# Joining the sums of the normed x in batch 7, and four small columns, on GpSimd in place of VectorE

## The chip, the cores and the metric

The kernel runs on one core of a Trainium2 chip. Its engines are TensorE (PE in the rows), VectorE (DVE), ScalarE (ACT), GpSimd (POOL) and SyncE (SP), which issues most DMAs. Each engine works through its own list of instructions in the order in which the program gives them, and engines meet at semaphores. The metric is the device time of one execution in microseconds (us).

## The reference

The input x has 8 batches of 512 tokens with 128 features. In short, with the parts that matter here:

```
xn = layernorm(x)
s  = attention block(xn)                      # linear attention, layernorm, gated FFN, layernorm
gf = global_net(mean over the tokens of xn)   # three small layers: gelu, gelu, sigmoid
out = xn
for _ in range(3):
    tf  = coupling_net(out)                   # four layers per token: gelu x3, sigmoid
    c   = 0.1 + adaptive_range * (0.7 * gf + 0.3 * tf - 0.5) * 2
    out = out + c * twist(out)
y = x + s * silu(out)
```

The mean over the tokens is one vector of 128 features for each batch. It enters the global net, and the net's result `gf` enters every step of the coupling.

## The kernel before

The work is written out by hand, engine by engine, with semaphores between them. It falls into three stages.

The first stage is a loop over the 8 batches. GpSimd norms x (`norm_x`), TensorE turns it and projects it to q, k, v and to the first layer of the coupling net, in tiles of 128 tokens, ScalarE and VectorE make the features (`kf` is VectorE's, `pq` a copy by ScalarE), and TensorE sums k and v over the tokens (`sum_kv`, L1145). VectorE copies that sum (`copy_kv`, L710), divides the attention by its denominator (`attend`, L726) and takes moments of the result for the second layernorm (L642, L653). From the moments GpSimd makes mean and reciprocal deviation (`rstd_of(1, b)`: L269, L270, L271, L282). Batches 0 to 4 of the normed result `x1n` are made by ScalarE, 5 to 7 by GpSimd (`norm_x1`, L302). GpSimd multiplies them by a row (`scale_x1`, L310), and it negates half of a twisted copy of xn (`negate_twisted`, L316). GpSimd's loop runs to iteration 9, two beyond the last batch, since `rstd_of(1, b - 2)` lags by two.

The normed x is turned into a high and a low part for an exact product, `xT_hi` by ScalarE and `xT_lo` by VectorE. Both instructions also add up their elements over the 512 tokens, into `sum_hi` and `sum_lo` (together `sums`), one column for each batch. Joined, `ctx_sum` is the sum over the tokens that the global net begins with. Semaphore `ctx_ready` tells TensorE of it.

The second stage is the coupling net, for 4 pairs of batches and 3 cycles. TensorE and ScalarE take turns, layer by layer. It begins on TensorE with the first product of the global net, and the wait for `ctx_ready` stands in front of that product:

```
            pe.wait_ge(small_loaded, 16)
            global_layer(0)
            pe.wait_ge(kf_ready, NTILE)
            layer_1(0)
            numerator(BATCHES - 1)
            global_layer(1)
```

The third stage is the gated FFN with the second layernorm, and the stores.

Four small columns of constants (`half_b4`, `half_gb3`, two columns of `gain`) are made from the loaded column block `col`; `cols_ready` tells ScalarE of them, which waits for it ahead of its first step of the global net.

Of the kernel before, what the change touches and what calls it, by code (L numbers as in the profile page):

```python
# [25 lines left out]
ALU = mybir.AluOpType  # L26
# [3 lines left out]
BATCHES, SEQ, D = 8, 512, 128  # L30
# [15 lines left out]
BASE_COUPLING, W_GLOBAL, W_TOKEN = 0.1, 0.7, 0.3  # L46
BLK = D // 4
OFFSET = 0.25
# [5 lines left out]
COL = {name: i for i, name in enumerate(COLS)}  # L54
# [6 lines left out]
def gated_block(nc, x, w_first, w_small, w_ffn, w_down, cols, rows, out):  # L61
# [3 lines left out]
    with ExitStack() as ctx:  # L65
        def sb(name, shape, dt=F32):
            return ctx.enter_context(nc.sbuf_tensor(name, shape, dt))

        def sem(name):
            return ctx.enter_context(nc.semaphore(name))  # L70
# [6 lines left out]
        col = sb("col", [P, len(COLS)])  # L77
# [8 lines left out]
        half_b4 = sb("half_b4", [P, 1])  # L86
        half_gb3 = sb("half_gb3", [P, 1])
        gain = sb("gain", [P, 2])
# [37 lines left out]
        def in_pq(at, n):  # L126
# [17 lines left out]
        sums, ctx_sum = sb("sums", [P, 2, BATCHES]), sb("ctx_sum", [P, BATCHES])  # L144
        sum_hi, sum_lo = sums[:, 0], sums[:, 1]
# [31 lines left out]
        down_loaded, cols_loaded, rows_loaded = sem("down_loaded"), sem("cols_loaded"), sem("rows_loaded")  # L177
# [5 lines left out]
        ffn_hi_ready, pool_const, cols_ready, consts_ready = sem("ffn_hi_ready"), sem("pool_const"), sem("cols_ready"), sem("consts_ready")  # L183
        warm_ready, nm0_ready, xT0_ps, xT0_hi_ready, sums_ready, std0_ready = [
            sem(n) for n in ("warm_ready", "nm0_ready", "xT0_ps", "xT0_hi_ready", "sums_ready", "std0_ready")]
# [8 lines left out]
        xT_ps, xT_hi_ready, xT_lo_ready = sem("xT_ps"), sem("xT_hi_ready"), sem("xT_lo_ready")  # L194
# [5 lines left out]
        ctx_ready, gf_ps, gf_act, base_ready = sem("ctx_ready"), sem("gf_ps"), sem("gf_act"), sem("base_ready")  # L200
# [56 lines left out]
        def _(pool):  # L257
            steps = [0]

            def link(ins):  # L260

                steps[0] += 1
                ins.then_inc(pool_step, 1)
                pool.wait_ge(pool_step, steps[0])

            def power(i, b):

                pool.wait_ge(mv_ready[i], b + 1)
                pool.tensor_scalar(nm[i][:, b], mv[i][:, b, :, 0], -1.0, 0.0, ALU.mult, ALU.add)  # L269
                link(pool.tensor_scalar(ve[i][:, b], mv[i][:, b, :, 1], 1.0, LN_EPS, ALU.mult, ALU.add))  # L270
                return pool.tensor_tensor(rstd[i][:, b], ve[i][:, b], minus_half[:], ALU.pow)  # L271

            def norm_x(b):
                link(power(0, b))
                for t in range(TILES):
                    last = pool.tensor_scalar(xn_tok[:, b, t], x_tok[:, b, t], nm[0][:, b, t:t + 1],  # L276
                                              rstd[0][:, b, t:t + 1], ALU.add, ALU.mult)
                last.then_inc(xn_ready, 1)

            def rstd_of(i, b):  # L280
                link(power(i, b))
                pool.tensor_tensor(nmr[i][:, b], nm[i][:, b], rstd[i][:, b], ALU.mult).then_inc(rstd_ready[i], 1)  # L282
# [7 lines left out]
            def add_rows_to(b, tiles):  # L290

                ts = slice(tiles[0], tiles[-1] + 1)
                return pool.tensor_tensor(yb[b % 2][:, ts], yb[b % 2][:, ts], x_tok[:, b, ts], ALU.add)

            def norm_x1(b):

                pool.wait_ge(rstd_ready[1], b + 1)
                pool.wait_ge(x1n_ready, b)
                pool.wait_ge(x1T_ps, b - 1)
                pool.wait_ge(x1g_ready, b - 1)  # L300
                for t in range(TILES):
                    last = pool.tensor_scalar(x1n[:, b % 2, t], u1[:, b % 2, t], nm[1][:, b, t:t + 1],  # L302
                                              rstd[1][:, b, t:t + 1], ALU.add, ALU.mult)
                last.then_inc(x1n_ready, 1)
# [8 lines left out]
            def negate_twisted(b):  # L313
                pool.wait_ge(blocks_moved[b], 32)
                middle = tx_tok[:, b, :, BLK:3 * BLK]
                pool.tensor_scalar(middle, middle, -1.0, 0.0, ALU.mult, ALU.add).then_inc(tx_ready, 1)  # L316
# [34 lines left out]
            for b in range(BATCHES + 2):  # L351
                if b + 2 < BATCHES:
                    norm_x(b + 2)
                if b >= 2:
                    rstd_of(1, b - 2)
                if b - 2 >= ACT_NORMS:
                    norm_x1(b - 2)
                if 3 <= b < BATCHES + 1:
                    scale_x1(b - 3)
                for done in {6: (0, 1, 2), 7: (3, 4, 5), 8: (6,), 9: (7,)}.get(b, ()):  # L360
                    negate_twisted(done)
            for j in range(PAIRS):
                scalars_2(j)
            pool.wait_ge(r_ready, 2 * (PAIRS + 2))
# [12 lines left out]
            b = BATCHES - 3  # L377
# [5 lines left out]
            b = BATCHES - 2  # L383
# [242 lines left out]
        def _(dve):  # L626
# [7 lines left out]
            def link(ins):  # L634

                mark(ins)
                dve.wait_ge(dve_step, steps[0])
# [262 lines left out]
            def bias_rows():  # L900

                dve.wait_ge(mix_zero, 1)
                for i, name in enumerate(("bd", "b1")):
                    last = dve.tensor_copy(mix[:, CHUNK_ROWS[-1] + i:CHUNK_ROWS[-1] + i + 1],
                                           col[:, COL[name]:COL[name] + 1])
                last.then_inc(mix_ready, 1)

            def small_columns():

                bias_rows()  # L910
                dve.tensor_scalar(half_b4[:], col[:, COL["cn_b4"]:COL["cn_b4"] + 1], 0.5, None, ALU.mult)
                dve.tensor_scalar(half_gb3[:], col[:, COL["gc_b3"]:COL["gc_b3"] + 1], 0.5, None, ALU.mult)
                dve.tensor_scalar(gain[:, 0:1], col[:, COL["range"]:COL["range"] + 1], W_GLOBAL, None, ALU.mult)
                dve.tensor_scalar(gain[:, 1:2], col[:, COL["range"]:COL["range"] + 1], W_TOKEN, None,
                                  ALU.mult).then_inc(cols_ready, 1)

            def add_rows():

                dve.wait_ge(mix_ps, 1)
# [33 lines left out]
            for b in range(BATCHES):  # L953
                if b >= 2:
                    add_eps(b - 2)
                feature_q(b)
                if b >= 2:
                    invert_den(b - 2)
                feature_k(TILES * b)
                if b == 0:  # L960
                    measure_part(2, (3,)).then_inc(st_ready[0], 1)
                    moments(0, 2)
                if b == BATCHES - 1:
                    dve.wait_ge(sums_ready, 1)
                    dve.wait_ge(xT_lo_ready, BATCHES)
                    dve.scalar_tensor_tensor(out=ctx_sum[:], in0=sum_hi, scalar=-OFFSET * SEQ, in1=sum_lo,
                                             op0=ALU.add, op1=ALU.add).then_inc(ctx_ready, 1)
                if b >= 1:
                    copy_kv(b - 1)
                if b >= 2:  # L970
                    attend(b - 2)
                feature_k(TILES * b + 1)
                if b == 0:
                    small_columns()
                if 1 <= b < BATCHES - 1:
                    lo_x(b + 1)
                if b >= 2:
                    measure_u1(b - 2)
                feature_k(TILES * b + 2)
                if b == 0:  # L980
                    lo_x(1)
                if b >= 2:
                    moments(1, b - 2)
                feature_k(TILES * b + 3)
                if b + 3 < BATCHES:
                    dve.wait_ge(x_loaded[b + 3], 16)
                    measure(0, b + 3, x_tok[:, b + 3])
                if 3 <= b < BATCHES - 1:
                    lo_x1(b - 3)
                if b + 3 < BATCHES:  # L990
                    moments(0, b + 3)

                if b == 0:
                    dve.wait_ge(xT_lo_ready, 1)
                    dve.tensor_tensor(sums[:, :, 0], half_sums[:, 0], half_sums[:, 1], ALU.add).then_inc(sums_ready, 1)
                    add_rows()
                if b == 1:
                    dve.wait_ge(ffn_hi_ready, 1)
                    dve.scalar_tensor_tensor(out=ffn_lo[:], in0=ffn_raw[:], scalar=col[:, COL["g1"]:COL["g1"] + 1],
                                             in1=ffn_hi[:].bitcast(F32), op0=ALU.mult,  # L1000
                                             op1=ALU.subtract).then_inc(ffn_ready, 1)
# [426 lines left out]
```

## Time and profile before

| what | value |
|---|---|
| time, median of 3 runs | 165.39 us (165.28 to 165.51) |
| time of the profiled execution | 163.89 us |
| its span, first to last instruction | 162.1 us |
| TensorE matmuls busy | 152.6 us, 94% of the span |
| VectorE busy | 137.4 us, 85% |
| ScalarE busy | 131.6 us, 81% |
| GpSimd busy | 116.9 us, 72% |
| mean granted TensorE clock | 0.986 of full speed |

The profile is of one execution; start times in the rows are microseconds from the span's start. Busy shares are means over all stages. TensorE is nearly always busy, so the question at any place is which wait of TensorE ends last there.

### The profile page before, as it was taken

What the parts mean: (1) busy time and instruction counts of PE and PEld (TensorE: products, weight loads), DVE (VectorE), ACT (ScalarE), POOL (GpSimd) and SP (SyncE); (2) the same over time, 40 slices, a digit from 0 to 9 for tenths busy, and PEclk for the clock granted to TensorE, in tenths of its full rate; (3) what the DMA queues carried; (4) which work ended last, traced back from release to release, by engine and by line L of the source; (5) the groups of instructions that cost most, each with busy time, mean ns of one, the idle gap of its engine ahead of it and who ended that gap; (6) DMA issues with size and microseconds to landing.
All of it is one profiled execution on the core that took longest, in us unless ns stands there. A gap on an engine that the chain in (4) does not pass through costs nothing.

```text
span 162.1 us, 3409 instructions
## 1 busy us (share of the span) xinstructions
PE 152.6 (94%) x934; PEld 117.0 (72%) x934; DVE 137.4 (85%) x549; ACT 131.6 (81%) x345; POOL 116.9 (72%) x202
## 2 busy tenths in 40 slices
PE   7889999999999899999999999999999999999940
PEld 7567988888888595545554565788888888888840
DVE  2998699899988998299999968978767999978893
ACT  3989796998999978999999986995648985844950
POOL 0078676699981869995089597379999998896573
PEclk9999999999999999999999999999999999999995
DMA  5997333030230000000000000000000110110113
GB/s 172 256 382 167 65 67 69 0 69 19 50 65 0 2 6 0 0 0 4 0 0 0 4 4 0 0 0 4 0 0 7 60 65 6 65 67 0 65 65 129
DMA packets 11923, 7.83 MB, mean 48 GB/s; under 512 B 8961, under 2 KB 9729, under 8 KB 11905
## 3 DMA queue, kind: packets, MB, share of 16 engines
q1 hardware_dynamic: 11472, 7.28, 15.5%
q10 hardware_dynamic: 432, 0.34, 0.6%
q8 instruction: 7, 0.11, 0.3%
q14 instruction: 12, 0.09, 0.2%
HBM read 3.43 MB, written 2.10 MB: 34 GB/s over the span
## 4 chain that ended last, share of the span: by engine, by line
PE 82%; ACT 7%; issue 3%; DMA 2%; DVE 2%; POOL 2%; POOLq 0%; ACTq 0%; DVEq 0%
PE bank L1074 11%; PE bank L1266 10%; PE bank L1191 7%; PE bank L1255 7%; PE bank L1257 7%; PE bank L1256 7%; PE bank L1203 4%; PE bank L1145 4%; PE bank L1216 4%; PE bank L1132 3%; PE bank L1133 3%; PE bank L1136 3%; PE bank L1156 3%; DMA col<-in_cols 2%; PE bank L1281 2%
## 5 line engine op out<-in xcount | busy, mean ns | idle before, releaser
L515 ACT ACTIVATE pq<-bank,bffn 128x512 f32<-128x512 f32 (+1 forms) x24 | 16.1, 682 | 9.3 <-PE bank L1257 9.3
L271 POOL TENSOR_TENSOR rstd<-ve,minus_half 128x4 f32<-128x4 f32 x21 | 21.2, 1011 | 1.7
L816 DVE SCALAR_TENSOR_TENSOR pq<-bank,bffn,pq 128x512 f32<-128x512 f32 (+1 forms) x24 | 17.6, 739 | 5.2 <-issue 2.4
L1255 PE MATMUL bank<-x_hi,ffn_hi 128*128 128x512 f32 (+1 forms) x48 | 20.5, 427 | 0.0
L1256 PE MATMUL bank<-x_lo,ffn_hi 128*128 128x512 f32 (+1 forms) x48 | 18.9, 395 | 0.0
L1257 PE MATMUL bank<-x_hi,ffn_lo 128*128 128x512 f32 (+1 forms) x48 | 18.9, 394 | 0.0
L1266 PEld LDWEIGHTS bank<-wd,pq 128*128 128x128 f32 x144 | 17.9, 191 | 1.3
L1266 PE MATMUL bank<-wd,pq 128*128 128x128 f32 x144 | 18.0, 274 | 0.0
L455 ACT ACTIVATE q_stage<-bank,col 128x512 f32<-128x512 f32 x24 | 16.0, 677 | 0.1
L269 POOL TENSOR_SCALAR nm<-mv 128x4 f32<-128x4 f32 x21 | 4.7, 223 | 15.4 <-DVE mv L653 15.4
L323 POOL TENSOR_TENSOR ab<-cpl 128x8 f32<-128x8 f32 x4 | 9.7, 2426 | 8.1 <-ACT cpl L487 8.0
L1145 PEld LDWEIGHTS bank<-v,kf 128*128 128x128 f32 x64 | 11.3, 189 | 4.7 <-DVE kf L703 1.6
L1132 PE MATMUL bank<-first_hi,xT_hi 128*128 128x512 f32 x32 | 14.5, 454 | 0.0
L1145 PE MATMUL bank<-v,kf 128*128 128x129 f32 x64 | 12.7, 281 | 0.6 <-DVE kv_sb L710 0.6
L1191 PE MATMUL bank<-q_stage,small 128*64 128x512 f32 x48 | 12.9, 618 | 0.0
L423 ACT COPY pq<-bank 128x256 f32<-128x256 f32 x32 | 12.8, 400 | 0.0
L276 POOL TENSOR_SCALAR xn_tok<-x_tok,nm,rstd 128x128 f32<-128x128 f32 x28 | 12.2, 448 | 0.8
L1133 PE MATMUL bank<-first_hi,xT_lo 128*128 128x512 f32 x32 | 12.6, 395 | 0.0
L419 ACT ACTIVATE ek<-bank,minus_one 128x128 f32<-128x128 f32 x32 | 12.1, 377 | 0.7
L1136 PE MATMUL bank<-first_lo,xT_hi 128*128 128x512 f32 x32 | 12.6, 393 | 0.0
L464 ACT ACTIVATE h<-bank,col 128x256 f32<-128x256 f32 x24 | 10.1, 470 | 1.7 <-PE bank L1191 1.7
L1216 PEld LDWEIGHTS bank<-small,h 128*128 128x128 f32 x48 | 6.3, 190 | 7.0 <-ACT h L471 6.1
(174 smaller groups left out, 457.7 us busy)
## 6 DMA issues: line engine op xcount, KB each, us to landing
x_tok<-in_x SPq DMA_DIRECT2D x8, 256.0 KB, 6.8
tx_tok<-xn_tok SPq DMA_DIRECT2D x16, 128.0 KB, 2.4
out<-pq SPq DMA_DIRECT2D x6, 256.0 KB, 2.0
r_tok<-in_w_ffn SPq DMA_DIRECT2D x1, 341.0 KB, 6.8
r_tok<-in_w_first SPq DMA_DIRECT2D x1, 320.0 KB, 3.5
out<-pq SPq DMA_DIRECT2D x2, 128.0 KB, 1.7
out<-pq ACTq DMA_DIRECT2D x1, 256.0 KB, 2.2
row<-in_rows SPq DMA_DIRECT2D x1, 192.0 KB, 6.3
```

The source lines that it names most:

```text
L271: return pool.tensor_tensor(rstd[i][:, b], ve[i][:, b], minus_half[:], ALU.pow)
L816: dve.scalar_tensor_tensor(out=hid[b % 2][0:m, c], in0=up_of(n)[0:m], scalar=bffn[0:m, CHUNKS + c:CHUNKS + c + 1], in1=sg[n % 2][0:m], op0 ...
L1074: last = pe.transpose(dst[:, t * P:(t + 1) * P], src[:, t], eye)
L1132: pe.matmul(dst[:], hi, first_hi[:, 0:4 * D], start=True, stop=False)
L1133: pe.matmul(dst[:], lo, first_hi[:, 0:4 * D], start=False, stop=False)
L1136: pe.matmul(dst[:], hi, first_lo[:, 0:4 * D], start=False, stop=True).then_inc(k_ps, 1)
L1145: pe.matmul(ps_kv[:, 0:D + 1], kf[:, n % 3], v1[:, n % 3], start=(t == 0), stop=(t == TILES - 1)).then_inc(kv_ps, 1)
L1191: last = pe.matmul(ps_h2[s % 2][64 * par:64 * par + 64, :], sm("cn_w2"), h1[:, s % 2, par], start=True, stop=True)
L1255: pe.matmul(dst[0:m], ffn_hi[:, w], x1_hi[:, b], start=True, stop=False)
L1256: pe.matmul(dst[0:m], ffn_hi[:, w], x1_lo[:, b], start=False, stop=False)
L1257: pe.matmul(dst[0:m], ffn_lo[:, w], x1_hi[:, b], start=False, stop=True).then_inc(done, 1)
L1266: last = pe.matmul(dst[:, t * P:(t + 1) * P], hid[b % 2][0:m, c, t * P:(t + 1) * P], wd[0:m, c], start=(c == 0), stop=(c == CHUNKS - 1))
```

## The change

Two pieces of work go from VectorE to GpSimd.

The join of the sums was one VectorE instruction in batch 7 (L966), with the offset and both sums in it. On GpSimd it is two instructions, the second dependent on the first, at the end of iteration 7 of GpSimd's loop. GpSimd waits for the same sums as VectorE did.

The four small columns were four VectorE instructions in batch 0. On GpSimd they are four instructions at the start of iteration 7. The two copies that stood in one function with them (`bias_rows`) stay where they were.

```diff
--- before.py
+++ after.py
@@ -292,6 +292,23 @@
                 ts = slice(tiles[0], tiles[-1] + 1)
                 return pool.tensor_tensor(yb[b % 2][:, ts], yb[b % 2][:, ts], x_tok[:, b, ts], ALU.add)
 
+            def join_sums():
+
+                pool.wait_ge(sums_ready, 1)
+                pool.wait_ge(xT_hi_ready, BATCHES - 1)
+                pool.wait_ge(xT_lo_ready, BATCHES)
+                link(pool.tensor_scalar(ctx_sum[:], sum_hi, -OFFSET * SEQ, 0.0, ALU.add, ALU.add))
+                pool.tensor_tensor(ctx_sum[:], ctx_sum[:], sum_lo, ALU.add).then_inc(ctx_ready, 1)
+
+            def small_columns():
+
+                pool.wait_ge(cols_loaded, 16)
+                pool.tensor_scalar(half_b4[:], col[:, COL["cn_b4"]:COL["cn_b4"] + 1], 0.5, 0.0, ALU.mult, ALU.add)
+                pool.tensor_scalar(half_gb3[:], col[:, COL["gc_b3"]:COL["gc_b3"] + 1], 0.5, 0.0, ALU.mult, ALU.add)
+                pool.tensor_scalar(gain[:, 0:1], col[:, COL["range"]:COL["range"] + 1], W_GLOBAL, 0.0, ALU.mult, ALU.add)
+                pool.tensor_scalar(gain[:, 1:2], col[:, COL["range"]:COL["range"] + 1], W_TOKEN, 0.0,
+                                   ALU.mult, ALU.add).then_inc(cols_ready, 1)
+
             def norm_x1(b):
 
                 pool.wait_ge(rstd_ready[1], b + 1)
@@ -351,6 +368,8 @@
             for b in range(BATCHES + 2):
                 if b + 2 < BATCHES:
                     norm_x(b + 2)
+                if b == BATCHES - 1:
+                    small_columns()
                 if b >= 2:
                     rstd_of(1, b - 2)
                 if b - 2 >= ACT_NORMS:
@@ -359,6 +378,8 @@
                     scale_x1(b - 3)
                 for done in {6: (0, 1, 2), 7: (3, 4, 5), 8: (6,), 9: (7,)}.get(b, ()):
                     negate_twisted(done)
+                if b == BATCHES - 1:
+                    join_sums()
             for j in range(PAIRS):
                 scalars_2(j)
             pool.wait_ge(r_ready, 2 * (PAIRS + 2))
@@ -905,15 +926,6 @@
                                            col[:, COL[name]:COL[name] + 1])
                 last.then_inc(mix_ready, 1)
 
-            def small_columns():
-
-                bias_rows()
-                dve.tensor_scalar(half_b4[:], col[:, COL["cn_b4"]:COL["cn_b4"] + 1], 0.5, None, ALU.mult)
-                dve.tensor_scalar(half_gb3[:], col[:, COL["gc_b3"]:COL["gc_b3"] + 1], 0.5, None, ALU.mult)
-                dve.tensor_scalar(gain[:, 0:1], col[:, COL["range"]:COL["range"] + 1], W_GLOBAL, None, ALU.mult)
-                dve.tensor_scalar(gain[:, 1:2], col[:, COL["range"]:COL["range"] + 1], W_TOKEN, None,
-                                  ALU.mult).then_inc(cols_ready, 1)
-
             def add_rows():
 
                 dve.wait_ge(mix_ps, 1)
@@ -960,18 +972,13 @@
                 if b == 0:
                     measure_part(2, (3,)).then_inc(st_ready[0], 1)
                     moments(0, 2)
-                if b == BATCHES - 1:
-                    dve.wait_ge(sums_ready, 1)
-                    dve.wait_ge(xT_lo_ready, BATCHES)
-                    dve.scalar_tensor_tensor(out=ctx_sum[:], in0=sum_hi, scalar=-OFFSET * SEQ, in1=sum_lo,
-                                             op0=ALU.add, op1=ALU.add).then_inc(ctx_ready, 1)
                 if b >= 1:
                     copy_kv(b - 1)
                 if b >= 2:
                     attend(b - 2)
                 feature_k(TILES * b + 1)
                 if b == 0:
-                    small_columns()
+                    bias_rows()
                 if 1 <= b < BATCHES - 1:
                     lo_x(b + 1)
                 if b >= 2:
```

On GpSimd the change stands at the end of iteration 6 and in iteration 7 of its loop. Before, the list reads there as follows (L310 is scale_x1, L316 the negations, L269 to L282 the root for the second layernorm, L302 norm_x1; `x3` and `x4` are repeats):

```order
L310 TENSOR_TENSOR x1g<-x1n,row 128x512
L316 TENSOR_SCALAR tx_tok<-tx_tok 128x4x64 x3
L269 TENSOR_SCALAR nm<-mv 128x4
L270 TENSOR_SCALAR ve<-mv 128x4
L271 TENSOR_TENSOR rstd<-ve,minus_half 128x4
L282 TENSOR_TENSOR nmr<-nm,rstd 128x4
L302 TENSOR_SCALAR x1n<-u,nm,rstd 128x128 x4
L310 TENSOR_TENSOR x1g<-x1n,row 128x512
L316 TENSOR_SCALAR tx_tok<-tx_tok 128x4x64 x3
L269 TENSOR_SCALAR nm<-mv 128x4
```

In the changed kernel the same piece, from the first negations on, with its new line numbers (L306 to L309 are the columns, L300 and L301 the join):

```order
L333 TENSOR_SCALAR tx_tok<-tx_tok 128x4x64 x3
L306 TENSOR_SCALAR half_b<-col 128x1
L307 TENSOR_SCALAR half_gb<-col 128x1
L308 TENSOR_SCALAR gain<-col 128x1
L309 TENSOR_SCALAR gain<-col 128x1
L269 TENSOR_SCALAR nm<-mv 128x4
...
L319 TENSOR_SCALAR x1n<-u,nm,rstd 128x128 x4
L327 TENSOR_TENSOR x1g<-x1n,row 128x512
L333 TENSOR_SCALAR tx_tok<-tx_tok 128x4x64 x3
L300 TENSOR_SCALAR ctx_sum<-sums 128x8
L301 TENSOR_TENSOR ctx_sum<-ctx_sum,sums 128x8
L269 TENSOR_SCALAR nm<-mv 128x4
```

The columns now stand between the negations of iteration 6 and the root of batch 5, and the join behind the negations of iteration 7.

On VectorE the join stood in batch 7 between the first kf of the batch (L703) and the copy of the kv sum of batch 6 (L710). Before:

```order
L718 RECIPROCAL rden<-den 128x4
L703 SCALAR_TENSOR_TENSOR kf<-ek,bank 128x128
L966 SCALAR_TENSOR_TENSOR ctx_sum<-sums 128x8
L710 COPY kv_sb<-bank 128x129
L726 SCALAR_TENSOR_TENSOR u<-bank,rden,xn_tok 128x128 x4
L703 SCALAR_TENSOR_TENSOR kf<-ek,bank 128x128
```

In the changed kernel:

```order
L739 RECIPROCAL rden<-den 128x4
L724 SCALAR_TENSOR_TENSOR kf<-ek,bank 128x128
L731 COPY kv_sb<-bank 128x129
L747 SCALAR_TENSOR_TENSOR u<-bank,rden,xn_tok 128x128 x4
L724 SCALAR_TENSOR_TENSOR kf<-ek,bank 128x128
```

The copy of the kv sum now follows the first kf directly.

## Rows read from the trace of the kernel before

**Rows 1.** The page's chain that ended last, shares of the span by engine.

```profile
PE 82%; ACT 7%; issue 3%; DMA 2%; DVE 2%; POOL 2%; POOLq 0%; ACTq 0%; DVEq 0%
```

**Rows 2.** The chain in order of time, from 57.5 us (start, us, what).

```profile
58.80 0.23 PE bank L1224 x2
...
59.09 1.28 ACT L446
```

**Rows 3.** Timeline of TensorE from 58.5 us (start, us, engine, line, instruction).

```profile
58.73 0.28 PE L1224 MATMUL bank<-ctx_sum,small 128*64 128x8 f32 x2
...
60.86 0.22 PE L1228 MATMUL bank<-gh,small 64*32 64x8 f32 x2
61.27 1.23 PE L1074 MATMUL bank<-small,pq 128*128 128x128 f32 x8 [0.19 <-ACT q_stage L455]
```

**Rows 4.** Timeline of GpSimd from 53 to 65 us.

```profile
53.73 1.30 POOL L310 TENSOR_TENSOR x1g<-x1n,row 128x512 f32<-128x512 f32 x1
54.99 1.17 POOL L316 TENSOR_SCALAR tx_tok<-tx_tok 128x256 f32<-128x256 f32 x3
57.82 0.20 POOL L269 TENSOR_SCALAR nm<-mv 128x4 f32<-128x4 f32 x1 [1.66 <-DVE mv L653]
58.08 0.20 POOL L270 TENSOR_SCALAR ve<-mv 128x4 f32<-128x4 f32 x1
58.36 1.01 POOL L271 TENSOR_TENSOR rstd<-ve,minus_half 128x4 f32<-128x4 f32 x1
...
62.69 1.18 POOL L316 TENSOR_SCALAR tx_tok<-tx_tok 128x256 f32<-128x256 f32 x3
63.81 0.22 POOL L269 TENSOR_SCALAR nm<-mv 128x4 f32<-128x4 f32 x1
```

**Rows 5.** Timeline of VectorE from 47.6 to 58 us.

```profile
47.71 0.29 DVE L703 SCALAR_TENSOR_TENSOR kf<-ek,bank 128x128 f32<-128x128 f32 x1
48.02 0.29 DVE L710 COPY kv_sb<-bank 128x129 f32<-128x129 f32 x1
...
53.86 0.29 DVE L703 SCALAR_TENSOR_TENSOR kf<-ek,bank 128x128 f32<-128x128 f32 x1
54.06 0.98 DVE L966 SCALAR_TENSOR_TENSOR ctx_sum<-sums 128x8 f32<-128x8 f32 x1
54.97 0.28 DVE L710 COPY kv_sb<-bank 128x129 f32<-128x129 f32 x1
...
57.37 0.36 DVE L653 BATCH_NORM_AGGREGATE mv<-st 128x2 f32<-128x6 f32 x4
```

**Rows 6.** Timeline of all engines from 12.3 us, in batch 0.

```profile
12.30 0.39 ACT L423 COPY pq<-bank 128x256 f32<-128x256 f32 x1
...
12.45 0.14 DVE L911 TENSOR_SCALAR half_b<-col 128x1 f32<-128x1 f32 x1
...
12.72 0.29 DVE L703 SCALAR_TENSOR_TENSOR kf<-ek,bank 128x128 f32<-128x128 f32 x1
```

**Rows 7.** GpSimd's groups by line: count | busy us, mean ns | idle.

```profile
L335 POOL TENSOR_TENSOR ab<-ab 128x8 f32<-128x8 f32 x4 | 0.8, 198 | 0.0
```

**Rows 8.** TensorE's last matmuls in its timeline; windows at the end, with PEclk.

```profile
155.22 0.61 PE L1305 MATMUL bank<-wd,pq 87*128 87x128 f32 x4
...
157.00:157.60 0.60, 0.00 (x0) 0.00 (x0) 0.60 (x5) 0.50 (x2) 0.52 (x2) 1.00 0.00 0
157.60:158.00 0.40, 0.00 (x0) 0.00 (x0) 0.40 (x3) 0.00 (x0) 0.40 (x2) 0.53 0.00 0
158.00:159.00 1.00, 0.00 (x0) 0.00 (x0) 1.00 (x6) 0.00 (x0) 0.92 (x2) 0.50 0.00 0
```

In the windows the columns are the stretch, its length, the busy time of TensorE, its weight loads, VectorE, ScalarE and GpSimd with their counts, the granted clock, the DMA share and GB/s.

**Rows 9.** The warm-up in TensorE's timeline; a later piece of the chain in time.

```profile
1.05 3.46 PE L1091 MATMUL bank<-r_tok 128*128 128x128 f32 x16 [1.05 <-DVE r_tok L923]
...
107.70 1.34 PE bank L1266 x12
```

**Rows 10.** Timeline of all engines from 57.4 us.

```profile
57.24 0.42 ACT L423 COPY pq<-bank 128x256 f32<-128x256 f32 x1
```

## The prediction

> **What bounds the kernel now.** I read the page's chain first: 82% of the span of the chain that ended last lies on TensorE and only 2% on GpSimd [rows 1]. So what GpSimd does costs nothing until TensorE waits for it, and a wait of TensorE in the middle of the program is paid nearly in full. Then I went to the place where the two joined sums are used: the chain in order of time shows TensorE's product with ctx_sum (L1224) at 58.80, and straight behind it ScalarE's table load for GELU, 1.28 us, which begins only when that product is done [rows 2]. From there the chain hops between TensorE and ScalarE. TensorE's own timeline gives the same place in its issue order: L1224 at 58.73, the next tiny product of the global net (L1228) at 60.86, the first layer of pair 1 at 61.27 after 0.19 us of waiting for ScalarE [rows 3]. The reader is to see that TensorE reaches L1224 at 58.73 and does not wait there: ctx_sum has then been ready for more than 3 us.
>
> **GpSimd's new queue.** GpSimd works strictly in the order written, so what matters is what stands ahead of the join. In the timeline of before GpSimd ends the three negations of iteration 6 at 54.99 + 1.17 = 56.16 and then sits idle for 1.66 us, until VectorE's moments of batch 5 let it begin iteration 7 at 57.82 [rows 4]. Iteration 7 (root of the variance, norm_x1(5), scale_x1(4), three negations) ends where the next one begins, at 63.81: 5.99 us [rows 4]. The join is written behind all of that.
>
> The four columns go into the idle stretch. Two independent small tensor_scalars start 57.82 and 58.08, 0.26 apart [rows 4]; four make 1.04 us, from 56.16 to 57.20. They cost nothing by themselves, because the 1.66 us of idle time cover them, and ScalarE asks for cols_ready only just ahead of its table load at 59.09. Without that cover they would delay everything behind them by 1.04 us.
>
> **VectorE's share.** The join on VectorE took 0.98 us, from 54.06 to 55.04, for 8 columns, and it ended 0.01 us after GpSimd's x1g product of iteration 6 (53.73 + 1.30 = 55.03) [rows 4, 5]. In the iteration before, the copy of kv_sb began 0.31 us after kf; here it began 54.97 - 53.86 = 1.11 after, so VectorE gets 0.80 us back [rows 5]. The moments of batch 5, which ended at 57.37 + 0.36 = 57.73, should then end at about 56.93, and GpSimd, which began 0.09 us behind them, could begin at 57.02. It is busy with the columns until 57.20, so it begins iteration 7 at 57.20, 0.62 us earlier than before. The bounds are 57.02 (columns cheaper) and 57.82 (VectorE gains nothing).
>
> The Trainium skill (SBUF — State Buffer, section SBUF: two separate sides) says that VectorE with two SBUF inputs and GpSimd exclude each other for a whole instruction; the two ends 0.01 us apart agree. By that rule GpSimd's own new two-input step could be held up as well; by the order of the program VectorE is out of work when it comes, since it waits for TensorE, and I add nothing.
>
> In batch 0 the four columns leave VectorE, 12.72 - 12.45 = 0.27 us. The kf behind them needs ScalarE's copy, which ends at 12.30 + 0.39 = 12.69; kf began at 12.72 and will begin there again [rows 6]. I cost this part at nothing; the cover is that copy, and without it the gain would be at most 0.27 us.
>
> **When the sums are ready.** 57.20 + 5.99 = 63.19 is the start of the join. Its first half to its dependent second half: like 58.08 to 58.36, 0.28 us [rows 4]. Its second half: like a 128x8 tensor_tensor on GpSimd, 0.20 us [rows 7]. 63.19 + 0.28 + 0.20 = 63.67, and about 0.1 us for the signal (GpSimd followed VectorE by 0.09) makes 63.8. TensorE comes to L1224 at 58.73 at the latest and stands there until 63.8: **5.1 us** of stall (4.9 with the columns cheaper, 5.7 if VectorE gains nothing). What VectorE's 0.80 us give TensorE ahead of this point is lost in the wait.
>
> Queued behind L1224 on TensorE are the transposes of layer_1(0), numerator(7), the rest of the global net and then all of the coupling net. ScalarE waits for L1224 with its table load, VectorE for numerator(7). So all three go on 5.1 us later, in the same order relative to each other. GpSimd has its batch 6 to do meanwhile, as before, and loses only its own slack ahead of the coupling net.
>
> **The clock.** TensorE then has idled for over 5 us. At the end of the trace the last matmuls end at 155.22 + 0.61 = 155.83, the granted clock is still 1.00 in 157.0 to 157.6, 0.53 in the next 0.4 us and 0.50 from 158 on [rows 8]: from 2.4 to 1.2 GHz within 1.8 us of idling. So I expect the half clock here too. The Trainium skill (TensorE: Matmul & The Clock Gate, section HAM oscillation — how this bites in real kernels) says the same of gaps between bursts: the next burst starts at half clock; by this rule the time is the 171.8 us worked out below, and without it 170.5. No row of before shows such a gap in mid-program, so its price is bounded by the warm-up. Its sixteen 128x128 passes took 3.46 us, 0.22 each, while twelve of that size later take 1.34 us, 0.11 each [rows 9]: half pace, although the clock column shows 1.00 there. I let the work behind the stall run at half pace for as long as that row, 3.46 us. Between L1224 and L1228 lie 60.86 - 58.73 = 2.13 us of TensorE work; 3.46 us at half pace do 1.73 of it, the other 0.40 go at full pace, which is 1.73 us late. The 0.41 us between 60.86 and 61.27 less some 0.2 for L1228, and the 0.19 us of waiting [rows 3], take up 0.4: **1.3 us** remain. The lower bound is nothing (the clock stays up), the upper one a half-pace stretch twice as long: 3.46 us late, less 0.4, 3.1.
>
> **The sum.** The profiled execution had 163.89 us, 162.1 of span and 1.8 around it; 5.1 + 1.3 = 6.4 makes a span of 168.5 and 170.3 us. The median of the three timed runs is 165.39, 1.5 above the profiled one; I add the same 6.4 to it: **171.8 us**.
>
> **Rivals.** (1) The stall without the clock: 165.39 + 5.1 = 170.5. For it speaks that the granted clock was 1.00 wherever TensorE worked; against it the fall after 1.8 us at the end [rows 8]. 18%. (2) The stall with a longer half-pace stretch: 165.39 + 5.1 + 3.1 = 173.6. For it speaks that TensorE, once behind, waits for ScalarE between its bursts. 14%. (3) On the other side: the sums are not late, and VectorE's gain counts. TensorE's last kv sums need kf, which needs ScalarE's last copy of pq, done at 57.24 + 0.42 = 57.66 [rows 10]; kf and the sums behind it would put L1224 at about 58.3 in place of 58.73, so 0.4 us less: 165.0. It decides where GpSimd ends the join by 58.3, and that needs 5 of the 6 us between its moments and the join to vanish, while the moments that it starts from end at 56.9 at the earliest. 2%. (4) The stall comes, but a later wait of another kind takes it up: 165.4. Against it stands the chain, which is TensorE nearly all the way, while GpSimd, the one engine that idles, waits for ScalarE and VectorE. 3%. My own case has 60%, and 3% are left for what I have not seen.
>
> **How the numbers follow.** The likeliest is 171.8. The range reaches from 170.3 (the stall at its lower bound of 4.9 and no clock loss, 165.39 + 4.9) to 173.4 (just short of rival 2's 173.6); below it lie rivals 3 and 4, above it part of rival 2. A change of 0.2%, 0.33 us, is about what a measurement of this kernel can tell from none. Slower by more than that: cases 1, 2 and mine, and most of the unseen, 95%; within it rival 4, 3%; faster rival 3, 2%.
>
> **What would show it.** Right: GpSimd's four columns near 56.2; its join of two small instructions at about 63.2, behind three negations; TensorE idle from some 58.3 to 63.8, waiting for GpSimd's ctx_sum; a granted clock of 0.50 for some us around and after that; VectorE's kv_sb copy of batch 7 about 0.8 us earlier; all later stages of unchanged length. Wrong: a ctx_sum that is ready before 59, a clock that stays at 1.00, or a stage behind the stall that is shorter than before by as much as the stall.

## The result, and the profile after

The changed kernel takes 171.44 us (median of 4 runs, 170.12 to 171.94) against 165.33 us beside it (median of 4): a ratio of 1.0355, 95% interval 1.0293 to 1.0417. Ratios compare fast executions alone, which matters for the join in the middle, below: the two longest of its five, over 1.5% above the shortest, count in its median but not in its ratio. The profiled execution has a span of 169.3 us, 7.2 us more than before, and a mean granted clock of 0.967.

The page's chain shows where to look. Before, GpSimd had 2% of it [rows 1]; now:

```profile
PE 78%; POOL 8%; ACT 4%; issue 3%; DMA 2%; DVE 2%; POOLq 0%; ACTq 0%
```

The chain in order of time has the hand-over from GpSimd to TensorE (start, us, what):

```profile
60.74 1.23 POOL x1g L327
61.97 1.13 POOL tx_tok L333 x3
63.10 0.24 POOL ctx_sum L300
63.34 0.07 issue
63.41 0.21 POOL ctx_sum L301
63.62 0.14 issue
63.76 0.36 PE bank L1231 x2
```

From 53.77 to 63.62 the chain runs on GpSimd alone, through the columns, the root, norm_x1, scale_x1, the negations and the join. GpSimd's and VectorE's timelines, to be read against [rows 4, 5]:

```profile
54.15 0.29 DVE L731 COPY kv_sb<-bank 128x129 f32<-128x129 f32 x1
54.98 1.17 POOL L333 TENSOR_SCALAR tx_tok<-tx_tok 128x256 f32<-128x256 f32 x3
56.12 0.19 POOL L306 TENSOR_SCALAR half_b<-col 128x1 f32<-128x1 f32 x1
...
56.56 0.37 DVE L674 BATCH_NORM_AGGREGATE mv<-st 128x2 f32<-128x6 f32 x4
56.78 0.19 POOL L309 TENSOR_SCALAR gain<-col 128x1 f32<-128x1 f32 x1
57.05 0.20 POOL L269 TENSOR_SCALAR nm<-mv 128x4 f32<-128x4 f32 x1
...
63.06 0.26 POOL L300 TENSOR_SCALAR ctx_sum<-sums 128x8 f32<-128x8 f32 x1
63.41 0.20 POOL L301 TENSOR_TENSOR ctx_sum<-ctx_sum,sums 128x8 f32<-128x8 f32 x1
```

The columns lie in what was idle time, 56.12 to 56.97, and GpSimd then follows VectorE's moments (end 56.93) at 57.05. TensorE's timeline, beside [rows 3]:

```profile
51.34 0.47 PE L1125 MATMUL bank<-xT_hi,first_hi 128*128 128x512 f32 x1
...
63.76 0.36 PE L1231 MATMUL bank<-ctx_sum,small 128*64 128x8 f32 x2 [5.25 <-POOL ctx_sum L301]
64.05 1.97 PE L1081 MATMUL bank<-small,pq 128*128 128x128 f32 x8
65.81 1.93 PE L1163 MATMUL bank<-kv_sb,q_stage 128*128 128x129 f32 x8
67.66 0.27 PE L1235 MATMUL bank<-gh,small 64*32 64x8 f32 x2
67.87 1.84 PE L1081 MATMUL bank<-small,pq 128*128 128x128 f32 x8
69.64 0.38 PE L1235 MATMUL bank<-gh,small 32*128 32x8 f32 x2
69.95 1.08 PE L1198 MATMUL bank<-q_stage,small 128*64 128x512 f32 x4
```

The same two marks in the kernel before, the first product of batch 7 and layer 2 of pair 0:

```profile
51.36 0.47 PE L1118 MATMUL bank<-xT_hi,first_hi 128*128 128x512 f32 x1
...
62.75 1.08 PE L1191 MATMUL bank<-q_stage,small 128*64 128x512 f32 x4
```

I measure from the first product of batch 7, since the place of that mark in the span differs by up to 0.9 us between executions (51.15 to 52.08 in the traces here). To the product with ctx_sum it was 58.73 - 51.36 = 7.37 us and is 63.76 - 51.34 = 12.42: 5.05 more. To layer 2 it was 11.39 and is 18.61: 7.22 more. From layer 2 to the end of the span it was 162.1 - 62.75 = 99.35 and is 169.3 - 69.95 = 99.35. So all of it arises between 58 and 70 us: 5.05 of stall and 2.17 behind it (TensorE's wait itself is 5.25, since it ran out of work earlier than before). The windows (columns as in [rows 8]) show what the 2.17 are:

```profile
61.00:62.00 1.00, 0.00 (x0) 0.00 (x0) 0.38 (x4) 0.00 (x0) 1.00 (x2) 1.00 0.00 0
62.00:63.00 1.00, 0.00 (x0) 0.00 (x0) 0.00 (x0) 0.00 (x0) 1.00 (x3) 0.81 0.00 0
63.00:64.00 1.00, 0.24 (x2) 0.27 (x2) 0.00 (x0) 0.00 (x0) 0.85 (x5) 0.50 0.00 0
64.00:69.00 5.00, 5.00 (x26) 4.73 (x26) 1.16 (x6) 2.95 (x5) 4.65 (x9) 0.50 0.00 0
69.00:70.00 1.00, 1.00 (x8) 0.77 (x7) 1.00 (x8) 0.94 (x2) 0.00 (x0) 0.78 0.00 0
```

The granted clock falls from 2.4 to 1.2 GHz during the stall (0.81 in the window from 62) and is back in the window from 69. From 64 to 69 TensorE works without a gap at half pace: eight transposes 1.97 us against 1.09 before. GpSimd is the only engine at work from 62 to 63; VectorE and ScalarE have run dry too.

### The profile page after: what moved, and what is told of

Read it like the earlier page. It is cut to its first block, busy times and chain, and to the rows that moved or that the text cites. A ratio compares the mean times of both kernels' runs of the same rounds, so it can differ in the third digit from the quotient of the medians.

```text
span 169.3 us, 3410 instructions
## 1 busy us (share of the span) xinstructions
PE 155.5 (92%) x934; PEld 119.8 (71%) x934; DVE 136.5 (81%) x544; ACT 132.0 (78%) x345; POOL 110.2 (65%) x208
## 4 chain that ended last, share of the span: by engine, by line
PE 78%; POOL 8%; ACT 4%; issue 3%; DMA 2%; DVE 2%; POOLq 0%; ACTq 0%
PE bank L1081 12%; PE bank L1273 9%; PE bank L1198 7%; PE bank L1262 7%; PE bank L1263 7%; PE bank L1264 7%; PE bank L1210 4%; PE bank L1163 4%; PE bank L1223 4%; PE bank L1152 3%; PE bank L1139 3%; PE bank L1140 3%; PE bank L1143 3%; DMA col<-in_cols 2%; PE bank L1288 2%
## 5 line engine op out<-in xcount | busy, mean ns | idle before, releaser
L340 POOL TENSOR_TENSOR ab<-cpl 128x8 f32<-128x8 f32 x4 | 3.6, 905 | 21.7 <-ACT cpl L508 21.7
L269 POOL TENSOR_SCALAR nm<-mv 128x4 f32<-128x4 f32 x21 | 4.7, 223 | 15.5 <-DVE mv L674 15.4
L276 POOL TENSOR_SCALAR xn_tok<-x_tok,nm,rstd 128x128 f32<-128x128 f32 x28 | 12.3, 452 | 0.8
```

## The experiments

The table gives all runs; "before" is the kernel before on the same chip. Its median lay at 164.2 to 165.8 us, depending on the chip, so a time is read against its own "before". That is not enough for small changes: where "before" is 165.67 or 165.8, the spans of the unchanged kernel are 163.3 to 164.3 us in 32 of 33 executions, against 161.9 to 162.8 where it is 164.2 or 164.28. There is no trace of the unchanged kernel in that longer course, and a ratio against it favours the other kernel. The traces and the spans decide below.

| run | us, median | before | ratio, 95% interval |
|---|---|---|---|
| columns only on GpSimd | 164.33 | 164.28 | 1.0005 (0.9984 to 1.0027) |
| join only on GpSimd, late | 171.66 | 164.28 | 1.043 (1.0376 to 1.0484) |
| TensorE kept busy in the stall | 168.78 | 164.28 | 1.0281 (1.0253 to 1.031) |
| join in the middle of iteration 7 | 169.04 | 165.8 | 1.0122 (1.0074 to 1.017) |
| columns, and join early, on GpSimd | 165.1 | 164.28 | 1.0053 (1.0031 to 1.0076) |
| join early on GpSimd, columns on VectorE | 164.3 | 165.8 | 0.9919 (0.9888 to 0.995) |
| join on VectorE, later | 163.95 | 165.8 | 0.9905 (0.9875 to 0.9936) |
| before, VectorE waits for GpSimd | 164.85 | 165.67 | 0.9963 (0.9941 to 0.9985) |
| columns and join early, VectorE waits | 164.81 | 165.67 | 0.9949 (0.9931 to 0.9967) |
| the change, VectorE waits | 172.08 | 165.67 | 1.0387 (1.0356 to 1.0418) |
| join on VectorE later, VectorE waits | 164.47 | 165.67 | 0.9936 (0.9916 to 0.9957) |
| before, once more | 164.71 | 164.22 | 1.0007 (0.9966 to 1.0048) |

The theory: GpSimd reaches the join 5 us after TensorE needs it, and the idle time costs the clock on top. Rivals: the columns or GpSimd's slower two-step join are part of the price; the 2 us behind the stall are not the clock's.

**One half of the change alone.** First without the moved join (VectorE's instruction is put back):

```diff
-                if b == BATCHES - 1:
-                    join_sums()
```

> Only the four columns go to GpSimd; the join is VectorE's again. Theory (the place of the join in GpSimd's list makes TensorE wait): no stall, the same as before within 0.2%, ratio 0.998 to 1.002; TensorE is at its product with ctx_sum near 58.7 us, and VectorE's join again takes about 0.98 us beside GpSimd's product. Rival (the columns, 0.9 us of GpSimd ahead of batch 5's root, are part of the loss): 0.2 to 1 us slower, with GpSimd beginning that root late.

Then without the moved columns (VectorE's four instructions are put back):

```diff
-                if b == BATCHES - 1:
-                    small_columns()
```

> Only the join goes to GpSimd, at the end of iteration 7; the columns are VectorE's again. Theory: as slow as the whole change, 171 us (170 to 172), TensorE at its product with ctx_sum at 63.7 to 63.8 us. Rival (columns part of the loss): 0.5 to 1 us faster than the whole change, with the product at about 62.8.

The columns alone change nothing (1.0005). The join alone costs what the change costs. TensorE in the trace of the join alone:

```profile
52.08 0.47 PE L1123 MATMUL bank<-xT_hi,first_hi 128*128 128x512 f32 x1
...
64.46 0.35 PE L1229 MATMUL bank<-ctx_sum,small 128*64 128x8 f32 x2 [5.21 <-POOL ctx_sum L301]
...
69.91 1.08 PE L1196 MATMUL bank<-q_stage,small 128*64 128x512 f32 x4
```

12.38 us to the product, 5.01 more than before. To layer 2 it is 17.83, 6.44 more than before, so 1.43 us lie behind the stall here against 2.17 in the changed kernel: that part varies between executions. The columns are not what differs, since they cost nothing alone.

**The clock.** TensorE gets work in the stall that no result needs:

```diff
+                    for _ in range(22):
+                        pe.matmul(bank[2][:, P:2 * P], eye, eye, start=True, stop=True)
                     pe.wait_ge(ctx_ready, 1)
```

> The whole change, and ahead of TensorE's wait for ctx_sum 22 products of the identity with itself into a free part of a PSUM bank, some 4.9 us of TensorE work that no result needs. Theory (5.0 us of stall and the rest the half clock behind it): the granted clock stays at 1.00, TensorE still starts on ctx_sum at 63.8, layer 2 of pair 0 comes 5.0 to 5.2 us later than before in place of 7.2, and the time is 170.4 us (170.2 to 170.7). Rival (the 2.2 us come from the engines' order behind the stall, not from the clock): the time stays at 171 to 172 and layer 2 comes 7 us late with the clock at 1.00.

```profile
51.31 0.47 PE L1125 MATMUL bank<-xT_hi,first_hi 128*128 128x512 f32 x1
...
58.31 5.08 PE L1231 MATMUL bank<-small 128*128 128x128 f32 x44
63.63 0.28 PE L1233 MATMUL bank<-ctx_sum,small 128*64 128x8 f32 x2 [0.24 <-POOL ctx_sum L301]
63.84 1.09 PE L1081 MATMUL bank<-small,pq 128*128 128x128 f32 x8
...
67.65 1.08 PE L1198 MATMUL bank<-q_stage,small 128*64 128x512 f32 x4
```

TensorE begins on ctx_sum at the same time as without the filling (12.32 us after the first product of batch 7), but the transposes take 1.09 us again, and layer 2 comes 16.34 us after the mark, 4.95 more than before: all of it stall. The windows from 58 to 68 us have a granted clock of 1.00 throughout. The expected time of 170.2 to 170.7 us was missed (168.78), as the kernel before is 1 us shorter here than I had reckoned with; by the spans of the profiled executions it is 167.0 - 162.1 = 4.9 us more than before. The time is 2.9 us below that of the late join alone on the same chip; by spans (166.8 to 167.4 against 168.1 to 169.4) some 2.2 of them lie inside the span. So the 2 us behind the stall are the clock's: the queue behind ctx_sum is the same, and only the clock differs.

**The place of the join.** The call of the join is moved between norm_x1(5) and scale_x1(4):

```diff
                 if b - 2 >= ACT_NORMS:
                     norm_x1(b - 2)
+                if b == BATCHES - 1:
+                    join_sums()
```

> The whole change, with the join between norm_x1(5) and scale_x1(4) in GpSimd's iteration 7. Theory: the join begins near 60.7 and TensorE stands until 61.4, a stall of 2.6 us against 5.0; the time follows the place: 165.3 + 2.6 = 167.9 us if the clock stays up, up to 2.2 us more where it falls. Rival (a fixed price of GpSimd's join wherever it stands): the same 171 us as the whole change.

```profile
51.27 0.47 PE L1125 MATMUL bank<-xT_hi,first_hi 128*128 128x512 f32 x1
...
61.32 0.25 PE L1231 MATMUL bank<-ctx_sum,small 128*64 128x8 f32 x2 [2.88 <-POOL ctx_sum L301]
...
65.31 1.08 PE L1198 MATMUL bank<-q_stage,small 128*64 128x512 f32 x4
```

The stall follows the place: 10.05 us to the product, 2.68 more than before, and 14.04 to layer 2, 2.65 more. In this execution the clock stayed at 1.00. The five times spread from 166.57 to 170.6, a wider spread than the theory's 2.2 us. Only the shortest has a trace, but the mean granted clock of each is on record: 0.992 in it, 0.986 at 167.69, and 0.967 at 169.04, as low as in the changed kernel. So the same stall seems to have cost the clock in one execution and not in another; the span is 2.5 us longer at 169.04 than at 166.57 (167.2 against 164.7). Where the half pace lay is not shown.

Now the join directly behind the columns, at the start of iteration 7:

```diff
                     small_columns()
+                    join_sums()
```

> The whole change, but the join stands right behind the columns, at the start of GpSimd's iteration 7, where GpSimd was idle before. Theory: ctx_sum is ready near 57.6, TensorE does not wait, the clock stays at 1.00, and VectorE's 0.8 us show as TensorE's arrival at its product near 58.3 in place of 58.73: 164.9 to 165.1 us, ratio 0.997 to 0.999. Rival (GpSimd's two-step join is itself slow or holds VectorE up): slower than before by 0.5 us or more, with no wait of TensorE for GpSimd.

The stall is gone (product 58.26, first product of batch 7 at 51.16: 7.10 us, 0.27 less than before), and yet the kernel is 0.5% slower than before. The expectation of 164.9 to 165.1 us was met in number by chance, since the kernel before was at 164.28 here; its ratio was missed. The rival's loss of 0.5 us or more came out, but not for its reason: the two steps of the join take 0.54 us (56.86 to 57.40), and VectorE waits for ScalarE meanwhile. Layer 2 comes at 62.28, 11.12 after the mark, so the gain is still there; from there to the end it takes 163.1 - 62.28 = 100.8 us, 1.45 more than before. GpSimd, VectorE and TensorE of this kernel in the coupling net:

```profile
81.23 12.96 POOL L340 TENSOR_TENSOR ab<-cpl 128x8 f32<-128x8 f32 x1 [3.26 <-ACT cpl L507]
94.29 0.21 POOL L341 TENSOR_SCALAR ab<-ab 128x8 f32<-128x8 f32 x1
...
98.79 1.89 DVE L805 TENSOR_SCALAR xn_tok<-xn_tok,ab 128x128 f32<-128x128 f32 x4 [1.25 <-POOL ab L352]
...
106.52 0.50 PE L1261 MATMUL bank<-x_hi,ffn_hi 128*128 128x512 f32 x1 [1.42 <-DVE pq L836]
```

The same place in the kernel before:

```profile
81.70 6.59 POOL L323 TENSOR_TENSOR ab<-cpl 128x8 f32<-128x8 f32 x1 [6.47 <-ACT cpl L487]
...
98.14 0.86 DVE L785 TENSOR_SCALAR xn_tok<-xn_tok,ab 128x128 f32<-128x128 f32 x4
```

A product of 8 columns, 0.2 us elsewhere, takes GpSimd 12.96 us here, and ends when VectorE's row of two-input updates (of r, and of pq between them) ends; VectorE then waits 1.25 us for `ab`, and TensorE, which works without a gap there in the kernel before, waits 1.42 us for VectorE's `pq`: that is the loss. The join is over by then for 24 us. A hold of 6.59 us, as in the kernel before, costs nothing: its stretch to the end is the 99.35 us that the changed kernel has with a first product of 0.37. The same with the columns left on VectorE:

> The join alone on GpSimd, at the start of iteration 7; the columns on VectorE as before. Theory: the same as with the columns on GpSimd too, 164.9 to 165.1 us, since the columns are hidden on either engine. Rival (columns cost on one of them): 0.2 to 0.5 us between the two.

Here that product took 0.44 us in the profiled execution, the span is 161.8, and the kernel is 0.8% faster than before. The time of 164.3 us is below the expected 164.9 to 165.1. In the traces both early joins come to layer 2 as soon after the mark (11.12 us), and the stretch from there to the end is 161.8 - 62.42 = 99.38 us here against 100.8: the difference of the two is the held-up product. In how many of the executions without a trace it was held up is not shown; their spans, 161.7 to 162.6 here and 163.1 to 163.9 there, fit. The ratios differ by more than that, because they stand against different medians of the kernel before.

**VectorE's 0.98 us.** The join stays on VectorE and moves behind `measure_u1` in batch 7, where GpSimd is idle:

```diff
                 if b >= 2:
                     measure_u1(b - 2)
+                if b == BATCHES - 1:
+                    dve.wait_ge(sums_ready, 1)
...
```

> The kernel before, with the join still on VectorE, but behind the statistics of batch 5 in batch 7, where GpSimd is idle. Theory (VectorE's join took 0.98 us only because GpSimd's two-input product ran beside it): the join takes 0.1 to 0.25 us, kv_sb is copied near 54.2, TensorE comes to ctx_sum near 58.3 to 58.4, and the time is 164.9 to 165.1 us, ratio 0.997 to 0.999. Rival (the join is slow on VectorE by itself): it takes about 1 us there too, and the time is the same as before or up to 0.5 us slower.

The join in the trace with the columns alone on GpSimd (old place), and here:

```profile
54.19 0.99 DVE L976 SCALAR_TENSOR_TENSOR ctx_sum<-sums 128x8 f32<-128x8 f32 x1
```

```profile
56.87 0.15 DVE L977 SCALAR_TENSOR_TENSOR ctx_sum<-sums 128x8 f32<-128x8 f32 x1
```

The same instruction takes 0.15 us where GpSimd does not run a two-input product beside it. The product with ctx_sum comes 7.10 us after the mark (51.84 to 58.94), as with the early join on GpSimd: 0.27 us gained, not the 0.4 expected. The expected time and ratio were missed: 163.95 against 165.8 us is 1.85 less (0.9905). What goes beyond 0.27 is the longer course of the kernel before on that chip; whether moving the join has taken the kernel out of that course no trace shows.

**The held-up product in the coupling net.** The texts on record call it a lottery. To take it out of the comparison, VectorE waits ahead of each r update of the second cycle until GpSimd has its first product of that pair:

```diff
                 dve.wait_ge(cpl_ready, s + 1)
+                if cycle == 1:
+                    dve.wait_ge(pool_step, first_product[j])
```

(`first_product` holds the count of GpSimd's steps at that product.) In the kernel before, with the early join, in the changed kernel, and with VectorE's later join:

> The kernel before, where VectorE waits, ahead of each of its four r updates of the second cycle, until GpSimd has the first of its small products of the same pair (ab<-cpl). Theory (this product is a lottery: held up for 0.4, 6.6 or 13 us by VectorE's row of two-input updates, and at 13 us VectorE later waits for ab and the execution is 1.4 us longer): the product takes 0.2 to 0.5 us in every execution, the tail from layer 2 of pair 0 to the end is 99.4 to 99.6 us, and the times lie close together at 163.8 to 164.2 us. Rival (the spread of the kernel's times comes from elsewhere): the times spread over 1.5 us as without the wait.

> The join at the start of GpSimd's iteration 7 (columns there too), with the same wait of VectorE for GpSimd's first product. Theory: TensorE reaches its product with ctx_sum 0.4 to 0.5 us earlier than before and the tail is no longer a lottery: 0.3 to 0.5 us less than the kernel before with that wait, 163.3 to 163.7 us. Rival (the early join costs 1 us somewhere behind): 164.5 us or more, as it was without the wait.

> The whole change, with the same wait of VectorE. Theory (5.0 us of stall and 1 to 2.5 us of half clock, whatever the lottery does): 6 to 7.5 us more than the kernel before with that wait, 170 to 171.5 us; the spread of some 1.5 us stays, since it is that of the clock. Rival (part of the 6 us comes from the lottery in the coupling net): less than 5.5 us more.

> The join on VectorE behind the statistics of batch 5, with the same wait of VectorE for GpSimd's first product. Theory (VectorE's join was slow only beside GpSimd's two-input product): the join takes 0.15 us and the time is 0.3 to 0.5 us less than the kernel before with that wait, the same as with the early join on GpSimd within 0.2 us. Rival (GpSimd is the better place for the join): 0.3 us or more behind the early join on GpSimd.

In the profiled execution of the kernel before with the wait the first product took 0.32 us. The times lie between 164.54 and 165.81 us, a spread of 1.3: the wait does not make them as close as expected, and its median of 164.85 is above the expected 164.2. The waits cost time themselves: layer 2 to the end takes 162.6 - 62.55 = 100.05 us, and 99.9 to 100.1 in the other three, where TensorE waits 0.4 to 0.5 us for VectorE's `r_tok`. And yet the kernel before is 0.4% shorter with the wait than without it on this chip (spans of 162.6 to 163.5 against 163.4 to 164.2, but for one). That fits a first product held for some 13 us in its longer course, but does not show it. With it the early join is no longer slower: 164.81 against 164.85 us. So the 0.8 us that it lost before were not the join's. The expected gain of 0.3 to 0.5 us (163.3 to 163.7) was missed in the median, and by its number the rival's 164.5 or more came out; the later join on VectorE shows 0.38 and so is 0.34 us ahead of the early one, not within 0.2. By the traces the two gain the same: layer 2 comes 11.11 and 11.12 us after the mark, against 11.40 in their partner, and the medians of their spans are 162.5 against 162.7. The changed kernel is 172.08 - 164.85 = 7.2 us slower than its partner, as much as by the spans; its time is above the expected 170 to 171.5, since that was reckoned from a shorter partner.

**The kernel before once more**, unchanged:

> The kernel before once more, unchanged, to see a profile of it beside its times. Theory (the kernel before has two lengths, some 1.4 us apart, by how long VectorE holds up GpSimd's first small product of the second cycle): if the profiled execution's own time is above 165 us, that product takes some 13 us and the stretch from layer 2 of pair 0 to the end is 100.7 to 100.9 us; if it is below 164.5 us, the product takes 0.4 to 6.6 us and the stretch 99.3 to 99.4. Rival (the two lengths come from somewhere ahead of the coupling net, or around the span): the stretch is 99.3 to 99.4 us whatever the time.

Inconclusive: the profiled execution took 164.88 us, between the two marks, with a product of 6.61 us and a span of 162.3. So 2.6 us lay around the span, against 1.8 in the execution of before. The stretch from layer 2 to the end is 162.3 - 62.97 = 99.33 us, what the rival expects at any time: the extra time of this execution lies around its span. No execution of the kernel before with a product of 13 us was caught.

## Why the prediction was right

The mechanism was right at each step, but that the sum came so close (171.8 against 171.44) is luck: two errors cancel. By the profiles the change costs 7.2 us and not 6.4, as the clock's term was 0.9 too small; and the 1.5 us by which the median of the kernel before lay above its profiled execution, which I carried over, is only 0.3 in the changed kernel, 1.1 less.

- **The columns cost nothing.** Shown: they ran at 56.12 to 56.97 under the idle time, and alone they give a ratio of 1.0005. ScalarE's copy hid their removal from VectorE in batch 0, where VectorE now waits in their place and begins kf at 12.70, in place of 12.72:

```profile
12.70 0.29 DVE L724 SCALAR_TENSOR_TENSOR kf<-ek,bank 128x128 f32<-128x128 f32 x1 [0.20 <-ACT pq L444]
```

- **VectorE gets 0.80 us back.** kv_sb began 0.82 us earlier. GpSimd's iteration 7 began at 57.05 and not at the 57.20 forecast, as the columns took 0.93 us and not 1.04.
- **The join at 63.19, ready for TensorE at 63.8.** Measured 63.06 and 63.76. The stall of 5.1 was 5.05; moving the join half way up halved it, and moving it to the top removed it.
- **The clock, 1.3 us.** This term was mis-sized: 2.17 us in the profiled execution. I let the half pace last 3.46 us, which covers most of the work up to L1235; the work from the product to L1235 took 3.90 us against 2.13, 1.77 late, where I had 1.73. But the clock came back only in the window from 69, so the eight transposes of layer 1 of pair 1 ran mostly at half pace too and added 0.6 us; and the waits took up 0.2 us and not 0.4. With TensorE kept busy the whole term vanished; with the late join alone it was 1.43, and 2.11 in the change where VectorE waits. It is no constant.
- **Nothing takes it back later.** Shown: 99.35 us from layer 2 to the end in both.
- **6.4 us on the median.** By spans the change costs 7.2 us, by the medians beside each other 6.1. I assumed that what lies around the span stays: the profiled execution of before had 1.8 us around it, executions of the changed kernel 1.8 to 2.8. On the chip where the kernel before had a median of 164.28 the late join alone cost 7.4 us. Why the median of the kernel before was 1.4 us above its profiled execution on one chip and 0.4 above it on another was not settled. Part is time around the span (1.8 to 2.8 us). Where the median is 165.67 or 165.8, the span itself is longer, and the held-up product can be the cause of that. Beside the changed kernel it was 165.33, but the spans of those executions are not on record. So the 7.2 us of the profiles are the surer price of the change.
- **Rival 3** (sums in time, 0.4 us less) came true where the join was moved up, with 0.27 us at TensorE's product. The gain is smaller because TensorE got to the product at 7.10 us after the mark, 58.46 on the scale of before, and not at 58.3.

## What to carry to other kernels

An engine's idle time says that it has room for work, not that it can deliver it in time: read what stands ahead of the moved step in the new engine's list, and when that ends, against the moment at which the consumer asks. A stall of TensorE can have a second price, the half clock behind it, so that here a stall of 5 us cost 6.4 to 7.2; one of 2.7 us cost no more than itself in the execution with a trace. And a small step that seems slow on one engine may only be held up by its neighbour: another place on the same engine gave the gain that the other engine was meant to give.

## What the runs showed that I had not expected

- The first of GpSimd's small two-input products in the second cycle (8 columns) took 0.36 to 0.44 us, 6.6 or 12.96 us beside the same row of VectorE's two-input updates, and only at 12.96 was the rest of the kernel longer, by 1.45 us. In the ten traces without the added wait the length goes with the moment at which it begins: 6.6 us where that was 0.15 or 0.16 us ahead of VectorE's first r update of the cycle (before, before once more, columns only), 12.96 where it was 0.22 ahead (columns and join early), and 0.44 or less from 0.04 ahead to 0.05 behind (the other six). So less than a tenth of a microsecond, set by a change 24 us earlier, went with 1.45 us at the end. The Trainium skill (SBUF — State Buffer, section SBUF: two separate sides) says that the two exclude each other for a whole instruction; the traces agree with VectorE's join (0.98 us beside GpSimd's product, 0.15 alone), but at 12.96 us GpSimd was held through a whole row of instructions, not one, and at 6.6 it got through in the middle of the row. Why it gets through where it does stays open.
- The granted clock can hold through a stall: with 2.88 us of waiting it stayed at 1.00 in the execution with a trace. With 5.2 us of waiting it fell in all three traces (the change, with and without VectorE's wait, and the late join alone). By the means of the windows it fell some 4 us after TensorE's last work in the change and 2.5 us after it in the late join alone, and it came back 5.7 and 4.2 us after the work began again. A stall of one length does not have one price.
